# Eleven split and five whole blocks in group 0 of a graph aggregation

### Which function is being tuned?

```python
def _L0_gnn_ref(X, H):
    msg = jnp.matmul(H.T, X)
    inv_deg = 1.0 / H.sum(axis=0)
    inv_deg = jnp.where(jnp.isinf(inv_deg), 0.0, inv_deg)
    return msg * inv_deg[:, None]
h = jnp.maximum(_layernorm(x, axis=-1), 0.0)
x = x + _L0_gnn_ref(h, adj)
```

### What does the change do?

In group 0 the sixteen blocks are divided 11 split and 5 whole, where they were 10 and 6; the other groups stay at 12 and 4. GpSimd adds three blocks of degrees in group 0, where it added two, so VectorE keeps eight. Five whole blocks go into two banks as three and two. Since the banks no longer hold equal numbers, ScalarE copies them out with one operation for each bank, and VectorE computes the inverse degrees bank by bank (four small operations for each bank, in all groups), where one operation or chain covered both.

```diff
@@ -34,21 +34,22 @@
     GROUPS = N // GROUP_COLS
     BLOCKS = GROUP_COLS // P
 
-    SPLIT = (10, 12, 12, 12)
+    SPLIT = (11, 12, 12, 12)
     WHOLE = tuple(BLOCKS - s for s in SPLIT)
     SUM_W = D + 1
     WHOLE_BANKS = 2
-    PER_BANK = tuple(w // WHOLE_BANKS for w in WHOLE)
+
+    PER_BANK = tuple((-(-w // 2), w // 2) for w in WHOLE)
     PER_ROUND = BANK // P
     ROUNDS = 3
 
-    POOL_BLOCKS = (2, 4, 4, 4)
+    POOL_BLOCKS = (3, 4, 4, 4)
     MAX_COLS = max(SPLIT) * P
     HEAD = TILES % RAW
     ITERS = TILES // RAW
     assert D == P and RAW == 6 and RING == 3 and HEAD == 4
     assert all(-(-s // PER_ROUND) == ROUNDS for s in SPLIT) and SPLIT_BANK0 + ROUNDS == WHOLE_BANK0
-    assert all(n * WHOLE_BANKS == w and n * SUM_W <= BANK for n, w in zip(PER_BANK, WHOLE))
+    assert all(n[0] * SUM_W <= BANK for n in PER_BANK)
     assert all((s - n) * P <= 2 * BANK for s, n in zip(SPLIT, POOL_BLOCKS))
     assert WHOLE_BANK0 + WHOLE_BANKS == DEGREE_BANK0
 
@@ -93,7 +94,7 @@
         deg_pool = sb("deg_pool", [P, 2, max(POOL_BLOCKS) * P])
         deg_dve = sb("deg_dve", [P, 2 * BANK])
         split_sums = sb("split_sums", [P, MAX_COLS])
-        whole_sums = sb("whole_sums", [P, WHOLE_BANKS, max(PER_BANK) * SUM_W])
+        whole_sums = sb("whole_sums", [P, WHOLE_BANKS, max(n[0] for n in PER_BANK) * SUM_W])
         identity = sb("identity", [P, P])
         one = sb("one", [P, 1])
         stats = sb("stats", [P, RAW, 6])
@@ -184,8 +185,8 @@
 
             eng.wait_ge(semaphore, i + 1)
 
-        def whole_bank_sums(g):
-            return sums[:, WHOLE_BANK0:WHOLE_BANK0 + WHOLE_BANKS, 0:PER_BANK[g] * SUM_W]
+        def whole_bank_sums(g, b):
+            return sums[:, WHOLE_BANK0 + b, 0:PER_BANK[g][b] * SUM_W]
 
         def degree_columns(g):
             return sums[:, TURN_BANK, 0:SPLIT[g]]
@@ -365,8 +366,9 @@
                 act.wait_ge(whole_final, g + 1)
                 if g > 0:
                     act.wait_ge(whole_finished, g)
-                nc.scalar.activation(whole_sums[:, :, 0:PER_BANK[g] * SUM_W], whole_bank_sums(g),
-                                     ACT.Copy).then_inc(whole_copied, 1)
+                for b in range(WHOLE_BANKS):
+                    nc.scalar.activation(whole_sums[:, b, 0:PER_BANK[g][b] * SUM_W], whole_bank_sums(g, b),
+                                         ACT.Copy).then_inc(whole_copied, 1)
 
             def copy_split(g):
                 if g > 0:
@@ -555,10 +557,10 @@
                 instruction.then_inc(inv_step, 1)
                 dve.wait_ge(inv_step, steps[0])
 
-            def inverse(reciprocals, b0, banks, per_bank):
+            def inverse(reciprocals, b0, blocks):
 
                 def used(values):
-                    return values[:, b0:b0 + banks * per_bank].rearrange("p (b j) -> p b j", j=per_bank)
+                    return values[:, b0:b0 + blocks]
 
                 reciprocals(used(inv_deg))
                 step(nc.vector.tensor_scalar(used(inv_clamped), used(inv_deg), FLT_MAX, -FLT_MAX,
@@ -575,14 +577,18 @@
                     op0=ALU.mult, op1=ALU.add)
 
             def finish_whole(g, bank_sums):
-                whole = bank_sums.rearrange("p b (j w) -> p b j w", w=SUM_W)
-
-                def reciprocals(to):
-                    step(nc.vector.reciprocal(to, whole[:, :, :, D]))
-
-                inverse(reciprocals, SPLIT[g], WHOLE_BANKS, PER_BANK[g])
-                for j in range(WHOLE[g]):
-                    last = finish_block(g, SPLIT[g] + j, whole[:, j // PER_BANK[g], j % PER_BANK[g], 0:D])
+                b0 = SPLIT[g]
+                for bank in range(WHOLE_BANKS):
+                    blocks = PER_BANK[g][bank]
+                    whole = bank_sums(bank).rearrange("p (j w) -> p j w", w=SUM_W)
+
+                    def reciprocals(to):
+                        step(nc.vector.reciprocal(to, whole[:, :, D]))
+
+                    inverse(reciprocals, b0, blocks)
+                    for j in range(blocks):
+                        last = finish_block(g, b0 + j, whole[:, j, 0:D])
+                    b0 += blocks
                 last.then_inc(whole_finished, 1)
 
             def inverse_split(g):
@@ -593,9 +599,9 @@
                     else:
                         dve.wait_ge(degrees_final, 1)
                         degrees = degree_columns(g)
-                    step(nc.vector.reciprocal(to, degrees.rearrange("p (b j) -> p b j", b=1)))
-
-                inverse(reciprocals, 0, 1, SPLIT[g])
+                    step(nc.vector.reciprocal(to, degrees))
+
+                inverse(reciprocals, 0, SPLIT[g])
 
             def finish_round(g, r):
                 dve.wait_ge(turned, ROUNDS * g + r + 1)
@@ -606,8 +612,8 @@
             def finish_during(g, t):
 
                 if t == 2:
-                    dve.wait_ge(whole_copied, g + 1)
-                    finish_whole(g, whole_sums[:, :, 0:PER_BANK[g] * SUM_W])
+                    dve.wait_ge(whole_copied, WHOLE_BANKS * (g + 1))
+                    finish_whole(g, lambda b: whole_sums[:, b, 0:PER_BANK[g][b] * SUM_W])
                 if t == 11:
                     inverse_split(g)
                 if t in (13, 17, 21):
@@ -673,7 +679,7 @@
 
             g = GROUPS - 1
             dve.wait_ge(whole_final, GROUPS)
-            finish_whole(g, whole_bank_sums(g))
+            finish_whole(g, lambda b: whole_bank_sums(g, b))
             inverse_split(g)
             for r in range(ROUNDS):
                 finish_round(g, r)
@@ -688,15 +694,14 @@
             def multiply_whole(g, i, k, first, last):
                 if first and g > 0:
 
-                    pe.wait_ge(whole_copied, g)
+                    pe.wait_ge(whole_copied, WHOLE_BANKS * g)
                 raw, t = slot(g, i, k, RAW), tile_of(i, k)
-                for j in range(WHOLE[g]):
-                    c = split_cols(g) + j * P
-                    w = (j % PER_BANK[g]) * SUM_W
-                    mm = nc.tensor.matmul(sums[:, WHOLE_BANK0 + j // PER_BANK[g], w:w + SUM_W],
-                                          adj_raw[:, raw, c:c + P], h_all[:, t, 0:SUM_W],
-                                          start=first and j % PER_BANK[g] == 0, stop=last,
-                                          skip_group_check=True)
+                for b in range(WHOLE_BANKS):
+                    for j in range(PER_BANK[g][b]):
+                        c = split_cols(g) + (b * PER_BANK[g][0] + j) * P
+                        mm = nc.tensor.matmul(sums[:, WHOLE_BANK0 + b, j * SUM_W:(j + 1) * SUM_W],
+                                              adj_raw[:, raw, c:c + P], h_all[:, t, 0:SUM_W],
+                                              start=first and j == 0, stop=last, skip_group_check=True)
                 if last:
                     mm.then_inc(whole_final, 1)
```

### What did one profiled run look like?

The page is one execution under the profiler, slowest core; times in us unless marked ns, Lnnn a source line. Parts: engine busy times, 40 slices in busy tenths (PEclk is TensorE's granted clock), DMA queues, the critical chain, the costliest instruction groups (busy, mean ns, idle before and its releaser), DMA issues.

```text
span 796.0 us, 14973 instructions
## 1 busy us (share of the span) xinstructions
PE 784.9 (99%) x4756; PEld 693.1 (87%) x4756; DVE 767.1 (96%) x681; ACT 525.0 (66%) x859; POOL 578.5 (73%) x285
## 2 busy tenths in 40 slices
PE   8899999999999999999999999999999999999997
PEld 7799999999888888888888888888888888888886
DVE  6999999998999999999999999999999999999996
ACT  3998888876675655665576656655667655656652
POOL 3545454433476889999959669999996768999993
PEclk9999999999999999999999999999999999999999
DMA  9999999999999999999999999999999999999981
GB/s 339 403 402 361 368 349 336 352 343 333 350 346 350 340 374 360 370 354 368 357 345 341 338 332 402 364 373 354 351 360 334 345 335 359 392 370 354 361 314 53
DMA packets 51758, 277.23 MB, mean 348 GB/s; under 512 B 4304, under 2 KB 18384, under 8 KB 18960
## 3 DMA queue, kind: packets, MB, share of 16 engines
q1 hardware_dynamic: 51728, 276.84, 95.3%
HBM read 272.63 MB, written 4.19 MB: 348 GB/s over the span
## 4 chain that ended last, share of the span: by engine, by line
PE 89%; DVE 5%; issue 2%; DMA 2%; SPq 1%; ACT 0%; DVEq 0%; ACTq 0%
PE sums L720 59%; PE sums L696 30%; DVE sums L549 2%; DMA adj_raw<-in_adj_dram 2%; SPq L205 1%; DVE adj_lo L531 1%; DVE x_sb L573 1%; PE sums L751 0%; PE sums L778 0%; SPq L219 0%; ACT adj_hi L351 0%; PE sums L763 0%; DVE inv_finite L566 0%; ACT h_all L320 0%; DVE inv_deg L596 0%
## 5 line engine op out<-in xcount | busy, mean ns | idle before, releaser
L274 POOL TENSOR_TENSOR deg_pool<-deg_pool,adj_raw 128x512 f32<-128x512 f32 (+1 forms) x252 | 545.5, 2165 | 151.9 <-DMA adj_raw<-in_adj_dram 63.9
L351 ACT ACTIVATE adj_hi<-adj_raw 128x1536 fp32r<-128x1536 f32 (+1 forms) x256 | 366.9, 1433 | 252.2 <-PE sums L720 232.3
L531 DVE TENSOR_TENSOR adj_lo<-adj_raw,adj_hi 128x1536 fp32r<-128x1536 f32 (+1 forms) x256 | 441.4, 1724 | 12.7 <-ACT adj_hi L351 10.4
L720 PE MATMUL sums<-adj_hi,h_fixed 128*128 128x512 f32 (+1 forms) x1536 | 411.4, 401 | 0.7 <-ACT h_fixed L356 0.6
L696 PEld LDWEIGHTS sums<-h_all,adj_raw 128*128 128x128 f32 x2304 | 291.9, 191 | 23.2 <-issue 3.4
L720 PEld LDWEIGHTS sums<-adj_hi,h_fixed 128*128 128x128 f32 x1536 | 265.6, 189 | 43.4 <-ACT h_fixed L356 1.0
L696 PE MATMUL sums<-h_all,adj_raw 128*128 (+1 forms) x2304 | 298.6, 275 | 4.1 <-ACT adj_hi L351 4.0
L549 DVE TENSOR_TENSOR sums<-adj_raw,sums 128x1024 f32<-128x1024 f32 x248 | 302.2, 1218 | 0.0
L720 PE MATMUL sums<-adj_lo,h_fixed 128*128 128x512 f32 (+1 forms) x768 | 211.7, 382 | 0.2 <-DVE adj_lo L531 0.2
L720 PEld LDWEIGHTS sums<-adj_lo,h_fixed 128*128 128x128 f32 x768 | 139.9, 188 | 29.3 <-DVE adj_lo L531 0.6
L356 ACT ACTIVATE h_fixed<-h_all 128x256 fp32r (+1 forms) x256 | 101.8, 402 | 0.8 <-DVE h_all L521 0.8
(11 more groups left out here) (48 smaller groups left out, 118.8 us busy)
## 6 DMA issues: line engine op xcount, KB each, us to landing
adj_raw<-in_adj_dram SPq DMA_DIRECT2D x256, 1024.0 KB, 5.9
out_dram<-x_sb SPq DMA_DIRECT2D x3, 1024.0 KB, 8.6
x_sb<-in_x_dram SPq DMA_DIRECT2D x3, 768.0 KB, 13.6
out_dram<-x_sb SPq DMA_DIRECT2D x4, 256.0 KB, 2.3
x_sb<-in_x_dram SPq DMA_DIRECT2D x1, 384.0 KB, 7.8
x_sb<-in_x_dram SPq DMA_DIRECT2D x1, 256.0 KB, 2.8
x_sb<-in_x_dram SPq DMA_DIRECT2D x1, 0.5 KB, 9.5
```

What stands on the lines that cost most here:

```text
L274: nc.gpsimd.tensor_tensor(part, part, adj_cols, ALU.add).then_inc(pool_added, 1)
L351: nc.scalar.activation(adj_hi[:, s, 0:split_cols(g)], adj_raw[:, slot(g, i, k, RAW), 0:split_cols(g)], ACT.Copy).then_inc(hi_ready, 1)
L531: nc.vector.tensor_tensor(adj_lo[:, s, 0:cols], adj_raw[:, raw, 0:cols], adj_hi[:, s, 0:cols].bitcast(F32), ALU.subtract).then_inc(lo_read ...
L720: mm = nc.tensor.matmul(sums[:, SPLIT_BANK0 + b, 0:w], weights, moving[:, s, c:c + w], start=first and p == 0, stop=last and p == 2, skip_ ...
```

### What were the times without the change?

| | |
|---|---|
| time, median of 3 (lowest, highest) | 796.5 us (796.42, 798.26) |
| the profiled execution: its time, its span | 797.73 us, 796.0 us |
| busy PE / PE weight load / DVE / ACT / POOL | 99% / 87% / 96% / 66% / 73% |
| chain that ended last | PE 89%, DVE 5%, DMA 2% |
| HBM | 272.63 MB read, 348 GB/s over the span |
| granted TensorE clock | full throughout |

### What did the forecast say?

TensorE was taken to bound group 0, with VectorE setting the pace after the change while it prepares h. Gains of 1.8 and 1.0 us less 0.6 us gave 2.2 us, so 794.3 us, range 791.3 to 797.3.

### Did it help?

The kernel now needs 1.3% more time.

The changed kernel takes 807.17 us (median of 4 runs, 807.1 to 808.17) against 797.38 us for the kernel before on the same chip (796.42 to 798.98): ratio 1.0128, 95% interval 1.0116 to 1.0140. It is slower by about 9.8 us.

What follows compares the result with a forecast made beforehand.

Steps and rivals of the forecast that it cites:

- TensorE bound group 0 before and would save 0.08 us a tile: Group 0 from about 28 us: one more split block takes a tile from 3.09 to near 3.01 us, 4.6 us over 57 tiles.
- the 2.92 us for a tile with four whole blocks: Later groups: TensorE's time a tile with twelve split blocks, from 1163 matmuls in 200 us at 17 a tile.
- VectorE would need 3.05 us a tile: Group 0 while VectorE prepares h: 2.94 plus 0.11 us for the wider split sets the pace; 44 tiles gain 1.8 us.
- The strongest way to the other side: Group 0: wider GpSimd addition slows VectorE to 3.15 us a tile over 44 tiles, about 799 us; slower by over 0.3%: 0.09.
- the last 13 tiles: End of group 0, after VectorE's preparation of h: 0.08 us gained each, 1.0 us in all.
- The second inverse chain costs 0.6 us for all groups: Four tiny extra VectorE operations per group, counted as 0.6 us for all; the tail has idle VectorE time for its chain.
- The sum: Whole kernel: 1.8 + 1.0 - 0.6 = 2.2 us gained; faster by over 0.3% was given 0.44.

### Why was the prediction wrong?

Forecast 794.3 us (791.3 to 797.3), faster; measured 807.17 us, ratio 1.0128 (1.0116 to 1.0140).

**The cause.** In group 0 VectorE now sets the pace, at 3.26 us a tile where TensorE needs 3.03. GpSimd's degree addition, now 384 columns wide, holds some of VectorE's operations: while it runs, VectorE's remainder (the subtraction that gives `adj_lo`) and the small scalings for `h` stand still. Six tiles take VectorE 19.53 us; two remainders in them take 2.38 instead of 1.61 us, and `neg_mean`, a small scaling, takes 0.97 instead of 0.17 us, together 2.3 us of holds. With GpSimd cut back to 256 columns (the third block's degrees left out) and all else of the change kept, the kernel took 797.8 us, 9.3 us less. The width of the remainder is the other half of it: with the change's GpSimd width but a remainder of 1280 columns (the eleventh block's left out) it took 799.8 us, 7.4 us less, and GpSimd's 384 columns put into the old kernel cost nothing that could be measured (798.1 against 798.0 us). The two costs add up on VectorE, which had room for one:

| remainder, GpSimd columns | VectorE, six tiles | TensorE, six tiles | time |
|---|---|---|---|
| 1280, 256 (before) | follows TensorE | 18.5 us | 797.4 to 798.0 us |
| 1280, 384, ten split blocks | 18.74 us | 18.5 us | 798.1 us |
| 1280, 384, eleven split blocks | 18.79 us | 18.2 us | 799.8 us |
| 1408, 256 | 18.37 us | 18.2 us | 797.8 us |
| 1408, 384 (the change) | 19.53 us | 18.2 us | 807.2 us |

The three kernels with eleven split blocks also contain the 2.3 us of copying and inverting bank by bank. The rows add up: VectorE's own work in six tiles is 17.2 us with 1408 columns and 16.4 us with 1280, and the holds add 1.2 us behind additions of 256 columns (two remainders of 2.03 and 1.84 us, `neg_mean` 0.69 us) and 2.3 us behind those of 384.

**TensorE bound group 0 before and would save 0.08 us a tile: right in kind, a little too large.** The prediction put a tile at 3.01 us from 3.09. With GpSimd's additions cut to 16 columns, and the holds with them, TensorE alone runs at 3.03 us. With 256 GpSimd columns it begins group 1 at 208.40 us instead of 212.01, 3.6 us earlier, where 4.6 was forecast for TensorE alone (2.8 with VectorE counted in). Part of the excess is the 2.92 us for a tile with four whole blocks, which came from dividing all matmuls of a stretch by 17; some of those turn results, and in the timeline such a tile takes 2.95 us (397.74 to 400.69 us).

**VectorE would need 3.05 us a tile: the step that failed.** The prediction took the difference between means of 1559 and 1782 ns, which gives +0.11 us for 128 columns, and in its sum put nothing on the GpSimd addition that grows from 256 to 384 columns. For the wider remainder alone its figure was right: with the change but 256 GpSimd columns, VectorE took 18.37 us for six tiles, 3.06 a tile. The free durations (1.48, 1.61 and about 1.75 us) would have given about the same 0.13; the means of the old trace already held a mixture of free and held remainders, and its timeline had 1.91 us beside 1.48 where an addition overlapped. Four lines of it, three of VectorE and one of GpSimd (start us, us, what):

```profile
156.75 0.69 DVE L510 TENSOR_SCALAR neg_mean<-row_sum 128x6 f32<-128x6 f32 x1
...
158.31 0.74 POOL L274 TENSOR_TENSOR deg_pool<-deg_pool,adj_raw 128x256 f32<-128x256 f32 x1
...
158.49 1.91 DVE L531 TENSOR_TENSOR adj_lo<-adj_raw,adj_hi 128x1280 fp32r<-128x1280 f32 x1
...
161.45 1.48 DVE L531 TENSOR_TENSOR adj_lo<-adj_raw,adj_hi 128x1280 fp32r<-128x1280 f32 x1
```

What grew were the holds. In the old kernel about one remainder in six was held, for 0.43 us with a 0.74 us addition, and `neg_mean` took 0.69 us; in the changed one two in six are held, for 0.77 us with a 0.99 us addition, and `neg_mean` takes 0.97 us. It cannot be read from the later groups, although GpSimd adds 512 columns there: mostly it starts just after the remainder (257.84 against 257.67 us), and it is GpSimd that stands still (2.6 us an addition, 1.29 when free) while the remainder takes 1.75 us.

**The strongest way to the other side: the right mechanism, too small.** The prediction named exactly this slowing, by a wider GpSimd addition, at 3.15 us a tile and 799 us, and gave all slower outcomes a chance of 0.09. It was 3.26 us a tile, and it also ran into the last 13 tiles, where the prediction counted a gain because no `h` would be prepared there: between 186 and 202 us four remainders of 2.40 to 2.44 us followed one another, and the last preparation of `h` was still among them (194.23 us).

**The second inverse chain costs 0.6 us for all groups: mis-sized by four.** The four small operations that invert the degrees of the second bank cost 0.79 us in each of three groups, as each waits for the one before (they start some 0.2 us apart), and VectorE has hardly any slack there. Copying and inverting bank by bank, put alone into the old kernel, took 2.3 us (ratio 1.0029, 1.0019 to 1.0038).

**The sum.** The first matmuls of group 1, of the kernel before and of the changed one (start us, us, what):

```profile
212.01 1.05 PE L696 MATMUL sums<-h_all,adj_raw 128*128 128x129 f32 x8
...
217.82 1.05 PE L702 MATMUL sums<-h_all,adj_raw 128*128 128x129 f32 x8
```

Span 796.0 to 805.4 us: TensorE begins group 1 at 217.82 us instead of 212.01, which is +5.8 us (3.6 saved, 9.4 lost to VectorE's pace); the rest of the span is 3.6 us longer, of which the bank-by-bank part alone shows 2.4. The last 1.2 us lie in group 1. VectorE entered it 4.4 us ahead of TensorE before and 1.6 us ahead after; the changed kernel with GpSimd's additions cut to 16 columns, 4.3 us ahead again, took 192.64 us for group 1 against 193.75 us. The versions with a 1280-column remainder and with 256 GpSimd columns, 2.0 and 1.8 us ahead, took 193.23 and 193.37 us, in the same order. That the lost lead is the reason is argued from these numbers and not isolated, and 1.2 us is less than executions of one kernel differ by (796.42 to 798.98 us).

Even with shorter holds or hardly any there was no gain: with 256 GpSimd columns the 3.6 us saved in group 0 are met by 3.1 us more in the rest of the span, and with 16 columns the kernel took 797.85 us, level with the old one and not 794.3. Of the 3.1 us the bank-by-bank part explains 2.4; the rest stays open.

### What carries over to other kernels?

Price a shift of work to GpSimd in VectorE's time as well: look in the timeline, not in the mean, for VectorE operations of one shape with two durations, and take the difference as a hold that grows with the length of GpSimd's instruction. Count an engine's own work, its holds and its small extras together against the engine that bounds the loop; here each of two costs alone fitted in the slack and both did not, so one-at-a-time trials would have passed them both. Making GpSimd wait for VectorE's PSUM addition of the tile before did not help (809.0 us), because the hold moved to other operations.

### What did the runs show of the hardware?

- VectorE's SBUF-to-SBUF subtraction and GpSimd's addition do not share time here; the one that starts later stands still until the other has ended (0.99 us addition, remainder 2.38 instead of 1.61 us; the other way round, addition 2.28 us). VectorE's addition with one operand in PSUM was 1.22 us throughout, with GpSimd at work or idle. The Trainium skill, "SBUF — State Buffer", section "Who interferes with whom", states this: a VectorE instruction with two SBUF inputs and a GpSimd instruction that reads SBUF block one another fully, and one with at most one SBUF input does not contend outside the 2-port modes. The traces agree: the subtraction reads two SBUF operands and was held, the addition into PSUM reads one and was not.
- Tiny operations are held as long as large ones (0.8 to 1.0 us): `neg_mean`, 128 x 6, took 0.97 instead of 0.17 us in the changed kernel, `var_eps` 0.98 instead of 0.16 us with GpSimd paced, and `inv_finite`, 128 x 2, with only the bank-by-bank part in the kernel, took 1.13 us in the first chain of a group, where an addition of 1.29 us had begun 0.17 us before it, and 0.16 us in the second. `neg_mean` and `var_eps` read one SBUF operand only; in which mode they ran no run shows.
- The two engines fall into step. An addition held by one remainder ends 0.9 us after it, within the 1.13 us from the start of the PSUM addition to that of the next remainder, so that GpSimd's next addition begins 0.1 us ahead of that remainder and holds it for 0.77 us; while GpSimd has landed tiles to add, this repeats. This is read from the timeline; no run varied the length in small steps.
